# Copying attention heads into the stacks one head per slot, and weight loads ahead of the stacks on SyncE

### What is the reference?

```python
def _L0_xattn_ref(q, k, v, q_norm_w, k_norm_w, w_out):      # 16 heads, 4 KV heads, head width 32
    q, k = _rms_norm(q, q_norm_w), _rms_norm(k, k_norm_w)
    q = q.reshape(B, T, N_HEADS, hd).transpose(0, 2, 1, 3)
    k = k.reshape(B, T, N_KV_HEADS, hd).transpose(0, 2, 1, 3)
    v = v.reshape(B, T, N_KV_HEADS, hd).transpose(0, 2, 1, 3)
    q = q * cos + _rotate_half(q) * sin
    k = k * cos + _rotate_half(k) * sin
    qg = q.reshape(B, N_KV_HEADS, g, T, hd)
    scores = jnp.einsum('bgnqd,bgkd->bgnqk', qg, k) * scale
    scores = jnp.where(causal, scores, -1e+30)
    attn = jax.nn.softmax(scores, axis=-1)
    out = jnp.einsum('bgnqk,bgkd->bgnqd', attn, v)
    return out.reshape(B, N_HEADS, T, hd).transpose(0, 2, 1, 3).reshape(B, T, C) @ w_out.T
def _L0_ffn_ref(x, ...):
    probs = jax.nn.softmax(xt @ w_router, axis=-1)           # 128 experts, top 4
    topk_p, topk_idx = jax.lax.top_k(probs, TOPK)
    basis = jax.nn.silu(gate) * up                           # 8 pairs of 256 columns
    mixed = jnp.einsum('tek,tki->tei', mix[topk_idx], basis)
    out = jnp.einsum('teh,te->th', mixed @ w_down, coeff)
    return out + jax.nn.silu(xt @ shared_w_gate) * (xt @ shared_w_up) @ shared_w_down
x = x + _L0_xattn_ref(_layernorm(x), ctx_512, ctx_512, ...)  # x is 4 x 512 x 512 f32, ctx 4 x 512 x 128
x = x + _L0_ffn_ref(_layernorm(x), ...)
```

### What was edited?

Tiles of the second, third and fourth batch get explicit slots in tables; ropes and turns are where they were. The query stack of a tile, twelve DMAs in one slot before, now goes head by head, three DMAs each, over two to four slots beginning with the old one. A key stack of twelve DMAs is split into two pairs of heads with a slot each (both in slot 13 in the first batch). In a slot SyncE now issues the chunk of weights first, then key stacks, then query stacks, then context, x, rows and stores; the query stacks of the first batch stay last in their slots. The number, shape and source of the DMAs are the same.

```diff
--- before.py
+++ after.py
@@ -16,17 +16,25 @@
 
 LEAD = dict(inverse=-1, spread=2, second_pass=4, inverse_turn=5, values=9, high=0)
 
-FIRST_TILES = dict(rope=(-34, -32, -20, -12, -7, 6, 9, 16, 23, 30), turn=(-17, -13, -8, -1, 6, 12, 15, 21, 27, 34), stack=(7, 16, 22, 28, 35))
+FIRST_TILES = dict(
+    rope=(-34, -32, -20, -12, -7, 6, 9, 16, 23, 30), turn=(-17, -13, -8, -1, 6, 12, 15, 21, 27, 34),
+    stack=((), (), (), (), (7,) * 4, (13,) * 2, (16,) * 4, (22,) * 4, (28,) * 4, (35,) * 4))
+SECOND_TILES = dict(
+    rope=(-21, -15, -9, -3, 1, 2, 5, 9, 13, 21), turn=(-18, -12, -6, 0, 4, 5, 8, 12, 16, 24),
+    stack=((-16, -9), (-11, -11, -10, -9), (-5, -4, -3, -2), (1, 1, 2, 3), (5, 5, 6, 6),
+           (7, 8), (9, 10, 11, 12), (13, 14, 15, 16), (17, 18, 19, 20), (25, 26, 27, 28)))
+LATER_TILES = dict(
+    rope=(-21, -19, -11, -3, 1, 2, 5, 9, 13, 21), turn=(-18, -16, -8, 0, 4, 5, 8, 12, 16, 24),
+    stack=((-17, -16), (-15, -14, -13, -12), (-7, -6, -5, -4), (1, 1, 2, 3), (5, 5, 6, 6),
+           (7, 8), (9, 10, 11, 12), (13, 14, 15, 16), (17, 18, 19, 20), (25, 26, 27, 28)))
 
 THROUGH_DRAM = (5,)
 ROPE_DVE = (0, 1, 2)
 APART = 3
 STACKED_IN_PAIR = (1,)
 
-QUERY = dict(rope=-3, turn=0, stack=1)
-KEYS = dict(rope=(-21, 2), turn=(-18, 5))
-
-PREP = dict(key_squares=(-39, 4, -29, -8), key_scale=(-36, 5, -26, -1), query_scale=(-35, 9, -23, 4), key_stack=(1, 13, -16, 8))
+
+PREP = dict(key_squares=(-39, 4, -29, -8), key_scale=(-36, 5, -26, -1), query_scale=(-35, 9, -23, 4))
 SPLIT = dict(high=(3, 2), low=(2, 1))
 MOMENTS = (-39, -38, 4, 7, -32, -27, -6, -1)
 CONTEXT, STORED = -46, 0
@@ -328,21 +336,21 @@
 
         def tile_slot(n, name):
 
-            hb, i = n // NB, n % NB
-            if hb < H:
-                return FIRST_TILES[name][n]
-            if i == 0:
-                return batch_slot(hb // H) + KEYS[name][hb % H]
-            return span_slot(hb * KV + i - 3) + QUERY[name]
+            b, i = n // (H * NB), n % (H * NB)
+            return batch_slot(b) + (FIRST_TILES, SECOND_TILES, LATER_TILES)[min(b, 2)][name][i]
 
         def tiles_in(s, name):
             return [n for n in range(B * H * NB) if s == tile_slot(n, name)]
 
-        def queries_stacked_in(s):
-            for u in range(U0, NU):
-                if s == (FIRST_TILES["stack"][u - U0] if u < H * KV else span_slot(u - 2) + QUERY["stack"]):
-                    return u
-            return None
+        def stacked_in(s, keys):
+
+            found = []
+            for n in range(U0 + 1, B * H * NB):
+                b, i = n // (H * NB), n % (H * NB)
+                if (i % NB == 0) == keys:
+                    places = (FIRST_TILES, SECOND_TILES, LATER_TILES)[min(b, 2)]["stack"][i]
+                    found += [(n, j) for j, at in enumerate(places) if s == batch_slot(b) + at]
+            return found
 
         def of_half(s, name):
             for b in range(B):
@@ -449,10 +457,7 @@
             if u < U0:
                 return s_tl_a if j < 2 else s_tl, u + 2
 
-            all_heads = through_dram(query_tile(u))
-            return s_q[u % QR][0 if all_heads else j], sum(
-                (32 if j == 0 or all_heads else 0) if through_dram(query_tile(i)) else 48
-                for i in range(U0, u + 1) if i % QR == u % QR)
+            return s_q[u % QR][j], 48 * sum(i % QR == u % QR for i in range(U0, u + 1))
 
         def max_rows(u):
             return s_m[u % 2], 32 * ((u - KV) // 2 + 1)
@@ -642,44 +647,36 @@
                     e.wait_ge(made, n + 1)
                     e.dma_start(turned_copy[n, i].rearrange("d j q -> j d q"), f32(part[:, n % 2, :])).then_inc(s_stored[n % 2][i], 16)
 
-            def stack_keys(hb):
-
+            def stack_keys(n, i):
+
+                hb, j = n // NB, 2 * i
                 b, h = hb // H, hb % H
-                n = hb * NB
-                for j in range(0, KV, 2):
-                    c = b * KV + j
-                    if c >= KR:
-                        e.wait_ge(*second_pass_over(last_span(c + 1 - KR)))
-                    rows = (0, 0), (D, 0), (2 * D, 1)
-                    if not through_dram(n):
-                        e.wait_ge(s_tl, n + 1)
-                        for head in range(2):
-                            for row, i in rows:
-                                e.dma_start(f32(k_st[row:row + D, c % KR + head, h * Q:(h + 1) * Q]),
-                                            f32((turned_h, turned_l)[i][(j + head) * D:(j + head + 1) * D, n % 2, :])
-                                            ).then_inc(s_k[c // 2 % (KR // 2)][h], 16)
-                        continue
-                    for row, i in rows:
-                        e.wait_ge(*stored(n, i))
-                        e.dma_start(f32(k_st[row:row + D, c % KR:c % KR + 2, h * Q:(h + 1) * Q]),
-                                    turned_copy[n, i, :, j:j + 2, :]).then_inc(s_k[c // 2 % (KR // 2)][h], 16)
-
-            def stack_queries(u):
-
-                n = query_tile(u)
+                c = b * KV + j
+                if c >= KR:
+                    e.wait_ge(*second_pass_over(last_span(c + 1 - KR)))
+                rows = (0, 0), (D, 0), (2 * D, 1)
+                if not through_dram(n):
+                    e.wait_ge(s_tl, n + 1)
+                    for head in range(2):
+                        for row, part in rows:
+                            e.dma_start(f32(k_st[row:row + D, c % KR + head, h * Q:(h + 1) * Q]),
+                                        f32((turned_h, turned_l)[part][(j + head) * D:(j + head + 1) * D, n % 2, :])
+                                        ).then_inc(s_k[c // 2 % (KR // 2)][h], 16)
+                    return
+                for row, part in rows:
+                    e.wait_ge(*stored(n, part))
+                    e.dma_start(f32(k_st[row:row + D, c % KR:c % KR + 2, h * Q:(h + 1) * Q]),
+                                turned_copy[n, part, :, j:j + 2, :]).then_inc(s_k[c // 2 % (KR // 2)][h], 16)
+
+            def stack_queries(n, j):
+
+                u = n // NB * KV + n % NB - 1
                 if u >= QR:
                     e.wait_ge(*queries_read(u - QR))
-                if not through_dram(n):
-                    e.wait_ge(s_tl, n + 1)
-                    for j in range(G):
-                        for row, part in ((D, turned_h), (2 * D, turned_h), (0, turned_l)):
-                            e.dma_start(f32(q_st[row:row + D, u % QR, j, :]),
-                                        f32(part[j * D:(j + 1) * D, n % 2, :])).then_inc(s_q[u % QR][j], 16)
-                    return
-                for i, (row, copies) in enumerate(((D, 2), (0, 1))):
-                    e.wait_ge(*stored(n, i))
-                    e.dma_start(f32(q_st[row:row + copies * D, u % QR, :, :]),
-                                turned_copy[n, i].unsqueeze(0).broadcast_to([copies, D, G, Q])).then_inc(s_q[u % QR][0], 16)
+                e.wait_ge(s_tl, n + 1)
+                for row, part in ((D, turned_h), (2 * D, turned_h), (0, turned_l)):
+                    e.dma_start(f32(q_st[row:row + D, u % QR, j, :]),
+                                f32(part[j * D:(j + 1) * D, n % 2, :])).then_inc(s_q[u % QR][j], 16)
 
             def rows(u):
                 e.wait_ge(s_mout, u - KV + 1)
@@ -716,11 +713,14 @@
                 for n in tiles_in(s - STORED, "turn"):
                     if through_dram(n):
                         store_turned(n)
-                if (hb := of_half(s, "key_stack")):
-                    stack_keys(hb)
                 for i in range(WR, len(chunks)):
                     if s == chunk_slot[i - WR] + 2:
                         load_chunk(e, i)
+                for n, j in stacked_in(s, keys=True):
+                    stack_keys(n, j)
+                for n, j in stacked_in(s, keys=False):
+                    if n >= H * NB:
+                        stack_queries(n, j)
                 for b in range(2, B):
                     if s == batch_slot(b) + CONTEXT:
                         load_ctx(b)
@@ -739,8 +739,9 @@
                 for b in range(XR, B):
                     if s == START[2 * (b - XR + 1)] + DOWN + XLOAD:
                         load_x(b)
-                if (u := queries_stacked_in(s)) is not None:
-                    stack_queries(u)
+                for n, j in stacked_in(s, keys=False):
+                    if n < H * NB:
+                        stack_queries(n, j)
             for p in range(NT // 2):
                 e.wait_ge(s_out[p], 32)
```

### Where does the old version spend its time?

One profiled execution on the slowest core, in us unless ns is written; L12 is line 12 of the kernel. 1 busy time (PEld: TensorE's weight loads), 2 busy tenths in 40 slices (PEclk: granted clock), 3 DMA queues, 4 the chain that ended last, 5 costly groups with the idle time before them and its releaser, 6 DMA issues. The chain is left out here.

```text
span 839.9 us, 15209 instructions
## 1 busy us (share of the span) xinstructions
PE 783.9 (93%) x4180; PEld 610.7 (73%) x4180; DVE 664.1 (79%) x1635; ACT 578.4 (69%) x1413; POOL 525.0 (63%) x687
## 2 busy tenths in 40 slices
PE   3768899899999999989999999989999999999998
PEld 2645566677877777767777788767777787788876
DVE  7657678789888878889888878779878787688774
ACT  3867787677777767778777677678777775654542
POOL 5547457986488646997477834997566624661561
PEclk9969699999999999999999999999999999999999
DMA  8222144445445445744454435545445435454550
GB/s 300 104 68 80 28 130 166 142 143 168 155 161 170 149 156 174 230 144 129 147 192 161 153 119 182 168 143 174 148 162 169 152 114 173 158 184 130 205 192 26
DMA packets 57051, 127.02 MB, mean 151 GB/s; under 512 B 10920, under 2 KB 28040, under 8 KB 56968
## 3 DMA queue, kind: packets, MB, share of 16 engines
q1 hardware_dynamic: 56968, 126.04, 45.5%
HBM read 107.55 MB, written 4.46 MB: 133 GB/s over the span
## 5 line engine op out<-in xcount | busy, mean ns | idle before, releaser
L1602 PE MATMUL u<-w_h,t_h 128*128 128x512 f32 x640 | 258.9, 404 | 5.3 <-POOL w_l L889 2.7
L1259 DVE TENSOR_TENSOR w_l<-w_raw,w_h 128x512 fp32r<-128x512 f32 x288 | 253.4, 907 | 0.2 <-ACT w_h L931 0.2
L1602 PE MATMUL u<-w_l,t_h 128*128 128x512 f32 x640 | 251.2, 393 | 0.0
L1602 PE MATMUL u<-w_h,t_l 128*128 128x512 f32 x640 | 251.0, 392 | 0.0
L931 ACT ACTIVATE w_h<-w_raw 128x512 fp32r<-128x512 f32 x384 | 219.2, 621 | 13.4 <-DMA w_raw<-in_w_units 13.1
L889 POOL TENSOR_TENSOR w_l<-w_raw,w_h 128x512 fp32r<-128x512 f32 x96 | 138.2, 1440 | 98.3 <-ACT w_h L931 97.5
L965 ACT ACTIVATE scores<-scores,mx 128x384 f32<-128x384 f32 (+1 forms) x224 | 128.4, 573 | 78.3 <-DVE mx L1203 77.1
L1203 DVE CUSTOM_DVE_ANT_0 scores<-s,mask_qk 128x384 f32<-128x384 f32 (+1 forms) x224 | 112.3, 503 | 45.5 <-PE s L1480 44.8
L1602 PEld LDWEIGHTS u<-w_h,t_h 128*128 128x128 f32 x640 | 120.9, 189 | 33.7 <-issue 6.1
L897 POOL TENSOR_TENSOR macc<-macc,gb 128x256 f32<-128x256 f32 x112 | 103.5, 926 | 66.4 <-DVE gb L1360 66.0
L1602 PEld LDWEIGHTS u<-w_h,t_l 128*128 128x128 f32 x640 | 120.5, 188 | 27.1
(11 more groups left out here) (151 smaller groups left out, 1196.1 us busy)
## 6 DMA issues: line engine op xcount, KB each, us to landing
w_raw<-in_w_units SPq DMA_DIRECT2D x160, 512.0 KB, 4.2
w_raw<-in_w_out_t SPq DMA_DIRECT2D x16, 512.0 KB, 5.0
w_raw<-in_shared_w_down SPq DMA_DIRECT2D x16, 512.0 KB, 4.5
q_st<-turned_h SPq DMA_DIRECT2D x232, 32.0 KB, 1.9
out<-x SPq DMA_DIRECT2D x16, 256.0 KB, 2.2
q_st<-turned_l SPq DMA_DIRECT2D x116, 32.0 KB, 1.9
x<-in_x SPq DMA_DIRECT2D x3, 1024.0 KB, 8.9
k_st<-turned_h SPq DMA_DIRECT2D x48, 32.0 KB, 1.9
```

Source lines behind the costliest of these rows:

```text
L1259: e.tensor_tensor(w_l[:, i % WR, k, :], w_raw[:, i % WR, k, :], f32(w_h[:, i % WR, k, :]), ALU.subtract).then_inc(s_wl, 1)
L1602: last = e.matmul(u_bank[n % 2][:], t[:, k, cols], ww[:, i % WR, k, :], start=(k == 0 and m == 0), stop=(k == KC - 1 and m == 2))
```

### What were the times without the change?

| what | value |
|---|---|
| time, median of 3 | 840.26 us (840.19 to 841.67) |
| span of the profiled execution | 839.9 us |
| TensorE matmul busy | 783.9 us (93%), 4180 |
| VectorE busy | 664.1 us (79%) |
| ScalarE busy | 578.4 us (69%) |
| GpSimd busy | 525.0 us (63%) |
| hardware DMA queue | 126.04 MB, 45.5% of 16 engines' span |

### What was expected?

TensorE, busy at full clock from 170 us on, was taken as the bound. From 840.3 us, 1.6 us of late-weight waits came off and nothing was added for later heads: 838.7 us, between 835.8 and 841.2.

### What happened to the run time?

About level: a run takes 0.44% less time than it did.

The changed kernel takes 836.52 us (median of 5 runs, 836.18 to 839.16) against 841.67 us (840.19 to 843.18) for the kernel before in the same series; the ratio is 0.9956, with a 95% interval of 0.9935 to 0.9977. The prediction was 838.7 us, from 835.8 to 841.2.

A forecast was written before the change was run, and what follows sets the result against it.

The forecast's parts named there:

- the sum: Whole kernel: 840.3 us less 1.6 us for late weights reaching TensorE, nothing added for later heads, giving 838.7 us.
- late weights: Chunks issued on SyncE behind bursts of copies come late; 3.2 us of this reaches TensorE, half caused by late loads.
- the wait for the remainder `w_l`: TensorE's waits for late weights: 2.7 us behind GpSimd's w_l and 0.5 us behind VectorE's, 3.2 us in all.
- ScalarE's 11.3 us of waits for weights: ScalarE, which rounds weights, stands 11.3 us in 12 waits; most should go, but ScalarE is not the bound.
- The term of 1.6 us: Gain at TensorE: half of its 3.2 us of waits for late weights, the half counted as caused by late loads.
- Weights first in a slot: On SyncE, weights first with only one head per slot should remove most of ScalarE's 11.3 us of waits.
- The later heads cost nothing: Heads copied later are still issued before the slot of their first scores, so nothing is added to the time.
- At most three slots: How far the later heads are moved at most, still ahead of the slot of their first scores.
- The rival: SyncE waits before copying heads, row maxima come later: 0.15 us in each of 28 tiles, 844.5 us; slower by over 0.2%: 0.13.

### Why was the prediction right, and which of its steps were not?

- **The outcome.** Faster by a little was forecast, 840.3 to 838.7 us; measured was 841.67 to 836.52 us, ratio 0.9956 (0.9935 to 0.9977). The direction and the range held, but not by the way that the sum took; that it came within 2.2 us of the time is luck. The main cause: twelve copies of a query stack in one slot held SyncE for 8 us, so a load of weights behind it went out late (at 252.72 instead of 247.51 us in two traces, of which 1.9 us is the lead that the faster one has by then, so 3.3 us). Spreading the stacks alone gave 836.75 us, all of the gain. Spreading just two of the 29 query stacks gave 839.59 us, 1.6 us less than the kernel before, and leaving just these two whole gave 839.71 us. So these two stacks carry about half of the gain of 4.4 us (1.6 us by this median, 2.1 us in the traces). How the other stacks give their part is open but for one place (under the size).
- **Where it reached TensorE.** The prediction named late weights, and that held, but it took their way to TensorE to be the wait for the remainder `w_l` (the part of a weight that its rounding leaves; 3.2 us, half of it to go). That step failed: these waits went from 2.7 and 0.5 to 3.4 and 0.6 us. What shrank was TensorE's wait for the rope of a tile, which it turns (transposes) next: from 8.3 us in 7 places to 4.9 us in 5, over the whole trace. The late load holds ScalarE for 1.40 us, the tanh behind it is late, VectorE waits 1.76 us, then GpSimd is late with the layer norm and the rope, whose last operation also takes 0.5 us longer there, and TensorE's turn waits 1.4 us, once in the second batch and once in the third. Comparing the starts of the same matmuls in two traces of nearly equal clock, each of the two gives 1.5 us and takes back 0.5 us some 4 us later, where the faster kernel waits for `w_l`: 2.1 us for both.
- **Why the tanh is late.** It started right behind the two roundings of weights, the first of which had waited 1.40 us for its DMA. The Trainium skill, "PSUM — Partial Sum Buffer", section "Engine vs sequencer instructions", says that the queues of ScalarE, VectorE and GpSimd are strict first in, first out. The trace agrees.
- **How much of ScalarE's wait would go.** The prediction had most of ScalarE's 11.3 us of waits for weights go. That failed: 8.6 us stayed after the change. Two traces of one kernel already differ by 1.9 us in this wait (11.3 and 13.2 us unchanged; 10.1 us with the spreading alone). What counts is which of the waits meets a tight chain.
- **The size.** The term of 1.6 us was mis-sized, and it was made of waits that did not shrink. The difference of medians is 4.4 us with the spreading alone (841.2 to 836.75) and 5.2 us with the whole change in its own series. Of the 4.4 us, 2.1 lie in the two turns, and 0.9 at 197 us, where the unchanged kernel (in its second trace) waits 0.8 us for `d_l` behind a load of `shared_w_down` that ScalarE had waited 1.15 us for; the spread kernel has no such wait. The first trace of the unchanged kernel has none there either; there TensorE was at half clock from 162 to 166 us. Of the four traces with whole stacks at that place and the old order within a slot, the two without half clock around 162 us have the wait (0.8 and 0.7 us) and the two with it have none. That the half clock gives SyncE time to catch up fits all four, but no run sets the clock, so it is argued, not shown. The other 1.4 us are spread over differences of 0.5 us or less and stay open; 0.5 us of them stand already in the first 10 us, ahead of every stack that was spread.
- **Weights first in a slot.** The prediction credited this part too. No gain from it can be seen: 836.52 us with it (ratio 0.9956) and 836.75 us without (0.9953). With the stacks still whole it costs 25 us (866.34 us), since SyncE then stands in the load's wait for TensorE instead of copying keys, and ScalarE waits 24.2 us in five places for a late load.
- **The later heads cost nothing.** That held. No new wait of TensorE for the stacks (`q_st`, `k_st`) is in the trace of after. "At most three slots" is true of the query heads; one pair of key heads moves by seven, and that move alone, on the kernel before, gave 840.28 us against 841.2 us. The rival, that SyncE in a load's wait would hold up copies and row maxima (844.5 us; with the 30 tiles whose stacks are split, not 28, it is 844.8 us), did not come. The 25 us of loads first with whole stacks came another way: the hold-up in SyncE reached the next load, and TensorE waited for what ScalarE, or VectorE behind it, made late, not for copies.
- **The clock was no cause.** TensorE's clock between 90 and 170 us was 0.91 before and 0.98 after, but 0.99 in a second trace of the unchanged kernel. Over the runs the mean granted clock was 0.974 to 0.986 unchanged and 0.978 to 0.982 changed.

### What carries over to other kernels?

When one engine issues all DMAs in program order, ask of each burst of small copies how long it holds that engine (here 0.6 us a copy, 8 us for twelve) against the slack of the next load behind it, and cut the burst before changing priorities: a load that waits for its buffer, put ahead of copies that are ready, blocks them. The cost of a late load need not show on the wait that names the loaded data; follow the engine that waited for it to what stands behind in its order, two or three engines on. And take a second trace of the unchanged kernel before a difference of a few us is explained, since here places where the clock happened to fall made 3.2 us of difference between the first two traces, whose spans are 4.0 us apart.

### What was unexpected in the hardware?

Two traces of the unchanged kernel have TensorE at half clock (1.2 of 2.4 GHz) in different places of the first 170 us. The first trace first:

```profile
94.00:100.00 6.00, 5.64 (x19) 4.22 (x18) 3.96 (x11) 5.10 (x16) 2.14 (x3) 0.50 0.00 0
158.00:164.00 6.00, 3.89 (x17) 2.87 (x16) 3.51 (x11) 3.03 (x11) 5.77 (x9) 0.85 0.80 269
```

```profile
94.00:100.00 6.00, 4.30 (x33) 2.47 (x31) 4.62 (x11) 5.18 (x16) 2.71 (x3) 1.00 0.00 1
158.00:164.00 6.00, 5.32 (x27) 4.45 (x28) 4.01 (x12) 3.25 (x11) 5.60 (x10) 1.00 0.46 160
```

At 0.50, 19 matmuls take 5.64 us; at 1.00, 33 take 4.30 us. The first place (0.62 against 0.81 from 84 to 102 us, so 6.8 us longer at half clock) and the second (0.79 against 1.00 from 160 to 168 us, 3.4 us longer) each cost some 1.6 us, against 4.4 us for the whole spreading of the stacks. From 82 to 88 us, where the clock falls in both, 25 matmuls ran in each trace; they were busy for 3.24 us at 0.93 and for 4.06 us at 0.79.

Also, the last operation of the rope on GpSimd took 1.24 us in one trace and 0.74 us in another for the same 128x256 elements. VectorE made a remainder beside it in both. With the stacks whole VectorE began that 0.01 us before GpSimd's operation:

```profile
271.56 0.67 DVE L1259 TENSOR_TENSOR w_l<-w_raw,w_h 128x512 fp32r<-128x512 f32 x1
```

With the stacks spread it began 0.34 us after it, and then VectorE's was the longer one, 0.95 us:

```profile
268.89 0.95 DVE L1256 TENSOR_TENSOR w_l<-w_raw,w_h 128x512 fp32r<-128x512 f32 x1
```

The Trainium skill, "SBUF — State Buffer", section "Who interferes with whom", says that VectorE and GpSimd share a port pair under an exclusive lock, and that an operation of VectorE with two inputs in SBUF contends there with one of GpSimd that reads SBUF. The trace agrees in that the two overlap and the one that began second is 0.3 to 0.5 us longer; no run isolates it.
